# Second layer's router: row table computed turned, and dummy matmuls in TensorE's idle time

### What does this kernel compute?

```python
    def _L1_ffn_ref(hidden, router_w, expert_bias, gate_w, up_w, down_w, shared_gate_w, shared_up_w, shared_down_w):
        ...
        logits = flat @ router_w.T
        scores = jnp.sqrt(jax.nn.softplus(logits))
        _, idx = jax.lax.top_k(scores + expert_bias, K)
        topv = jnp.take_along_axis(scores, idx, axis=1)
        topv = topv / (topv.sum(axis=-1, keepdims=True) + 1e-20)
        probs = jnp.zeros((T, E), flat.dtype).at[jnp.arange(T)[:, None], idx].set(topv)

        def body(acc, xs):
            wg, wu, wd, p = xs
            return (acc + p[:, None] * _clamped_swiglu(flat, wg, wu, wd), None)
        out, _ = jax.lax.scan(body, jnp.zeros_like(flat), (gate_w, up_w, down_w, probs.T))
        out = out + _clamped_swiglu(flat, shared_gate_w, shared_up_w, shared_down_w)
        return out.reshape(Bb, Ss, Dd)
```

### Which lines change?

The four steps of `rows_of` in the second layer become `columns_of`: the 64 columns of tile one-hots are the stationary operand and the 128 columns of place one-hots the moving one, so that the table comes out turned, 64 rows by 128 columns. ScalarE copies it from PSUM to SBUF, and TensorE transposes it back into the bank where VectorE reads it. Eight dummy matmuls are added behind the second layer's logits and 24 behind the semaphore that says the softplus is done; the dummies behind `place_choices` go from 10 to 12. The first layer keeps `rows_of`.

```diff
-WARM_TILES = 10
+WARM_TILES = 12
...
+        columns_bank = bank[2][:, 0:P]
...
+        columns = later(P)[0:2 * F1.packed, :]
...
             nc.scalar.activation(at_tile_flat[:, 0:n1], at_one_flat[:, 0:n1], ACT.Copy, scale=place_in_tile).then_inc(placed, 1)
+            act.wait_ge(columns_psum, 1)
+            nc.scalar.copy(columns, columns_bank[0:2 * F1.packed, :]).then_inc(columns_kept, 1)
             pairs(F1)
...
-                if F.f and g == 0:
-                    pe.wait_ge(placed, 1)
                 pe.wait_ge(at_ready[F.f], g + 1)
...
+            def columns_of(g):
+
+                m, n = F1.packed, F1.chosen * NT
+                both = at_tile_flat[:, 0:2 * m * n].rearrange("p (w i) -> p w i", w=2 * m)
+                if g == 0:
+                    pe.wait_ge(placed, 1)
+                pe.wait_ge(at_ready[1], g + 1)
+                for t in range(NT):
+                    i = NT * g + t
+                    ins = mm(columns_bank[0:2 * m, :], both[:, :, i], at_pos[:, g, :, t], i == 0, i == n - 1)
+                if g == F1.chosen - 1:
+                    ins.then_inc(columns_psum, 1)
+
+            def turn_columns():
+
+                m = F1.packed
+                pe.wait_ge(columns_kept, 1)
+                turn(row_bank[:, 0:2 * m], columns, ident[0:2 * m, 0:2 * m]).then_inc(rows_psum, 1)
...
+            keep_busy(8, 3)
             pe.wait_ge(softplus_ready, 2)
+            keep_busy(24, 3)
             place_choices(F1)
             keep_busy(WARM_TILES)
             for g in range(F1.chosen):
-                rows_of(F1, g)
+                columns_of(g)
+            turn_columns()
             keep_busy(2)
             end_pairs(F1)
```

More of the change, by code:

```diff
@@ L350, in program @@
         rows_psum = sem("rows_psum")
+        columns_psum = sem("columns_psum")
+        columns_kept = sem("columns_kept")
         tokens_known = sem("tokens_known")
```

### What did one profiled run look like?

How to read it: one execution, slowest core, us unless ns; L and a number is a source line. 1 busy time by engine, 2 the same in 40 slices (tenths; PEclk the granted TensorE clock), 3 DMA queues, 4 the chain that set the end, 5 groups by cost and what they waited for, 6 DMA issues and landing times.

```text
span 343.7 us, 6120 instructions
## 1 busy us (share of the span) xinstructions
PE 302.0 (88%) x1590; PEld 242.3 (70%) x1590; DVE 230.6 (67%) x793; ACT 182.7 (53%) x544; POOL 120.5 (35%) x136
## 2 busy tenths in 40 slices
PE   1994758799979999999989448999999999989995
PEld 1783646598857777778767425688888778868874
DVE  4899998938363333333488577478888878778665
ACT  3768847582235545555166701477677467665310
POOL 1114233600344324434023001765552066656400
PEclk9998765999999999999999858799999999999999
DMA  8893000398322111112995100332221022222396
GB/s 246 258 414 147 0 0 3 97 389 325 114 71 77 46 42 52 63 63 69 381 435 218 61 0 9 101 103 83 76 82 44 0 76 80 93 93 78 98 375 216
DMA packets 15312, 44.51 MB, mean 129 GB/s; under 512 B 3120, under 2 KB 9520, under 8 KB 14640
## 3 DMA queue, kind: packets, MB, share of 16 engines
q1 hardware_dynamic: 9200, 30.67, 23.5%
q0 software_dynamic: 4608, 12.59, 11.6%
q10 hardware_dynamic: 1472, 0.87, 1.0%
HBM read 34.68 MB, written 9.44 MB: 128 GB/s over the span
## 4 chain that ended last, share of the span: by engine, by line
PE 70%; DVE 13%; DMA 6%; issue 3%; POOL 3%; ACT 2%; SPq 1%; DVEq 0%; ACTq 0%; POOLq 0%
PE bank L1437 55%; PE bank L1434 12%; DMA space<-results 3%; PE bank L1686 2%; DMA space<-in_ctxt 2%; PE bank L1757 1%; POOL xr L525 1%; DVE space L935 1%; DVE amq L889 1%; SPq L439 1%; DMA space<-ln_rows,token_i 1%; DVE space L973 1%; DVE stats L864 1%; DMA results<-space,result_i 1%; ACT ln L556 1%
## 5 line engine op out<-in xcount | busy, mean ns | idle before, releaser
L1437 PE MATMUL bank<-space 128*128 (+4 forms) x650 | 158.4, 384 | 2.8 <-DVE space L966 1.4
L1437 PEld LDWEIGHTS bank<-space 128*128 128x128 f32 (+1 forms) x650 | 109.8, 185 | 26.7 <-issue 2.8
L486 POOL DMA_INDIRECT space<-ln_rows,token_i x48 | 45.7, 952 | 79.1 <-PE bank L1434 30.1
L1272 DVE SCALAR_TENSOR_TENSOR space<-space,keep,bank 128x256 f32 x86 | 41.3, 480 | 40.1 <-PE bank L1437 24.3
L493 POOL DMA_INDIRECT results<-space,result_i x48 | 46.7, 973 | 54.7 <-DVE space L1272 54.4
L1434 PE MATMUL bank<-cst,space 128*128 128x128 f32 (+1 forms) x285 | 54.2, 286 | 13.2 <-DMA space<-in_ctxt 7.0
L1434 PEld LDWEIGHTS bank<-cst,space 128*128 128x128 f32 (+1 forms) x285 | 38.4, 147 | 25.6 <-issue 11.2
L704 ACT ACTIVATE space<-space 128x128 f32<-128x128 f32 x71 | 22.1, 311 | 39.9 <-DVE space L1292 39.9
L1292 DVE TENSOR_SCALAR space<-bank 128x256 f32<-128x256 f32 x71 | 30.2, 425 | 12.5 <-PE bank L1437 9.6
L661 ACT COPY space<-space 128x256 f32 x84 | 34.7, 413 | 0.1
L710 ACT COPY space<-bank 128x128 f32<-128x128 f32 (+1 forms) x86 | 24.8, 288 | 18.5 <-PE bank L1434 18.1
(11 more groups left out here) (201 smaller groups left out, 392.9 us busy)
## 6 DMA issues: line engine op xcount, KB each, us to landing
space<-in_w SPq DMA_DIRECT2D x1, 6528.0 KB, 20.3
space<-in_w SPq DMA_DIRECT2D x1, 6144.0 KB, 20.3
space<-results SPq DMA_DIRECT2D x8, 512.0 KB, 7.4
space<-in_gu SPq DMA_DIRECT2D x1, 3520.0 KB, 11.2
ln_rows<-ln SPq DMA_DIRECT2D x8, 256.0 KB, 10.8
space<-results SPq DMA_DIRECT2D x8, 256.0 KB, 4.9
space<-in_dn0a SPq DMA_DIRECT2D x1, 1408.0 KB, 14.2
xr<-in_x SPq DMA_DIRECT2D x4, 256.0 KB, 5.8
```

The source lines that it names most:

```text
L486: nc.gpsimd.indirect_dma_start(xg[:, j % RING, :], None, ln_rows[f], bass.IndirectOffsetOnAxis(ap=token_i[:, j:j + 1], axis=0)).then_inc(i ...
L1272: nc.vector.scalar_tensor_tensor(out_tile, out_tile, keep[:, s:s + 1], bank[6 + s % 2][:, 0:D], ALU.mult, ALU.add).then_inc(t_y[f], 1)
L1437: return nc.tensor.matmul(dst, lhsT, rhs, start=start, stop=stop)
```

### How long did it take before?

| | |
|---|---|
| time, median of 3 runs | 345.95 us (344.57 to 347.55) |
| profiled execution | 345.53 us, span 343.7 us |
| busy share: PE, PEld, DVE, ACT, POOL | 88%, 70%, 67%, 53%, 35% |
| chain that ended last | PE 70%, DVE 13%, DMA 6% |

### Faster or slower?

Change in run time: +1.4%.

| | before | after |
|---|---|---|
| time, median of 4 runs each | 346.09 us (344.57 to 347.55) | 350.86 us (350.00 to 351.69) |
| span of the profiled execution | 343.7 us | 348.9 us |
| ratio after / before | | 1.0138, 95% interval 1.0105 to 1.0172 |

The kernel became slower by 4.8 us; a gain of about 1.15 us was forecast (from the 345.95 us known then to 344.8 us, range 343.0 to 346.5).

The account below looks back on a forecast made before the run. Bound there by a chain of VectorE work, short TensorE steps, 32 row-table matmuls and the gather; 0.65 + 1.05 - 0.75, about 0.95 us less, perhaps 0.2 more, gave 344.8 us, range 343.0 to 346.5.

Parts of the forecast that it names:

- 0.085 us for a turned matmul: Row table: 32 turned matmuls at an estimated 0.085 us each, 2.8 us in all instead of 3.82, gaining about 1.05 us.
- The round trip: After the row table: ScalarE's copy, the transposition and their hand-overs are new in the chain, costing about 0.75 us.
- The clock ahead of the router: Nine matmuls of place_choices: dummies hold the clock, so they take about 0.8 us instead of 1.45, gaining 0.65 us.
- a better clock behind: Behind the changed stretch: a better clock perhaps saves another 0.2 us.
- The strongest way to slower: Row table: clock falls or dummies outlast the wait; turned matmuls gain nothing or lose 1 us; kernel about 347.2 us.

### Why was the prediction wrong?

**The main cause.** The change streams twice as many spread columns: both one-hot operands lie with gaps between their columns, and turning the product makes the one with 128 columns the moving one. In the kernel before, a matmul streamed 64 columns 64 bytes apart past the array; after it, 128 columns 16 bytes apart. At both spacings a moving column costs about 1.85 ns, so the 32 matmuls went from 3.83 to 7.59 us in the chain. With only the turned table and no new dummies the kernel took 350.9 us, as with the whole change. In a run with sets of 16 matmuls at full clock, 128 moving columns took 0.234 us at 16 bytes apart, about 0.125 at 8 and 0.064 at 2 or 4, with the same packed stationary operand.

**The term that failed: 0.085 us for a turned matmul, a gain of 1.05 us.** This was the estimate for the turned form with half as many stationary columns and twice as many moving ones. It measured 0.237 us, a loss of 3.76 us. The estimate counted columns loaded against columns moving and mentioned the layout without pricing it. The row of before already held the price: 0.119 us for 64 moving columns at full clock is 1.86 ns a column, four times the 0.42 ns at which the contiguous dummies stream (0.215 us for 512). The moving columns had to be a suspect, and turning the product doubles them. By itself that row fits a slow weight load as well (the loads were busy for all of the 2 us from 208 to 210 us); the sets tell the two apart, as the same 128 stationary columns with 64 packed moving ones took 0.06 to 0.07 us instead of 0.12. The Trainium skill, "SBUF — State Buffer" (the note on cachelines in its section "Door 1: The DMA port swizzle (why `[64,N]` ≈ `[32,N]`)"), says that SBUF has 16-byte lines and that each access which crosses to a new one pays. The measured sets agree in kind: 16 and 64 bytes cost the same per column, 8 bytes about half. The same note of the Trainium skill holds that two hits on a line are enough for full bandwidth. Here they are not, as 8 bytes apart (two columns in 16 bytes, if the lines lie that way) took about 0.125 us where 4 bytes took 0.064, and the measurement decides.

**Even with the moving operand packed, this form had nothing to win.** The narrow stationary operand keeps its 64 columns 64 bytes apart, and that alone holds a matmul at 0.12 us, what a matmul took before. With 128 stationary columns 16 bytes apart and 64 packed moving ones a matmul took 0.06 to 0.07. The wide load was never the limit, so halving it could not help. The Trainium skill, "TensorE: Matmul & The Clock Gate", section "Weight-path perf modes — Fast Weight Load (FWL) and DoubleRow", says that a fast load by four parallel chunks applies to weights of exactly 128 columns that are not fp32. No run here shows whether that is why the narrow load is the slower one: the pair (128 columns at 0.07, 64 at 0.12) differs in the spacing too, and 64 stationary columns that were packed took 0.064.

**The round trip: 0.75 us forecast, 0.72 measured.** ScalarE's copy took 0.27 us, the transposition 0.38 at half clock, the rest is hand-overs. That step was right.

**The clock ahead of the router: 0.65 us forecast, 0.53 measured.** The nine matmuls went from 1.45 to 0.92 us, at full clock after about 1.6 us of idle time. With the dummies alone the kernel took 346.5 us beside 346.1, ratio 1.000 (0.9976 to 1.0025): a gain of that size is too small to be seen in the time. The further 0.2 us that the sum hoped for from a better clock behind did not come: in the changed kernel the clock fell at about 210.5 us instead of 212.5 and was back at 1.0 at about 224.2 us instead of 219.3.

**The strongest way to slower named the wrong culprit.** It put a slow row table down to a fallen clock and gave 347.2 us. The clock did fall, at about 210.5 us, but it cost the row table nothing. With the dummies alone the clock fell in the old row table too, which still took 3.83 us. With the turned table alone the clock stayed at 1.0 for its first 4.5 us or so, against 2 us with the whole change, and the 32 matmuls took 7.60 us against 7.59; the kernel took 350.9 us in both.

**Sum by the traces.** 3.76 (row table) + 0.72 (round trip) - 0.53 (place_choices) is 3.95 us. The two medians differ by 4.77, with an interval of 3.6 to 6.0 us (1.05% to 1.72%), which holds it. The profiled executions differ by 5.2 us: 1.2 us of it stand already at the end of the logits, in code that the change does not touch, and a gather that landed late left TensorE idle for 1.0 us near 227 us. Neither showed in the run with the turned table alone, which was as slow: its router began 0.13 us later than before. There the first gathered tile came 4.65 us later than before (222.93 against 218.28 us), which is what the row table, the round trip and that start add up to. The clock came back only near 226.3 us, against 219.3 before. The first 37 gathered matmuls took 8.8 us instead of 7.8, and from there on the expert pairs ran 5.65 us behind, of which 5.1 us is left at the end (348.8 against 343.7 us). So the trace puts about 1 us, more than the 0.8 us left over, on the longer stretch at half clock behind the gather, with a wait of 0.18 us for VectorE in it; no run varied that alone.

**Proof by repair.** With the place one-hots stored packed, the turned matmuls took 4.41 us and the kernel 347.9 us, 3 us less than with the change. VectorE needed 4.62 us instead of 2.49 to write them in that order, and the round trip was still to be paid, so this too stayed slower than before (ratio 1.006, 1.0028 to 1.0091).

### What carries over to other kernels?

Before operands change roles, divide the time of a matmul by its moving columns and compare with a contiguous one at the same clock: here 1.86 against 0.42 ns pointed at the spread of the moving operand. A set of matmuls with one operand changed at a time then shows whether it is that or the weight load. If it is the moving operand, swapping the two raises the limiting count, here from 64 to 128. A layout that suits the engine that writes (tiles innermost, quick on VectorE) may be paid by the one that reads; count both, as the packed form cost VectorE 2.1 us and saved TensorE 3.2.

### What did the runs show of the hardware that was not expected?

- A moving bf16 column that is 16 or 64 bytes from the next costs about 1.85 ns, and the time of such a matmul is the same at the granted clocks 1.0 and 0.5: 3.83 us for 32 with the clock at 1.0 throughout and with a fall to 0.5 in it; 7.60 and 7.59 us for the 32 turned ones with the fall 4.5 and 2 us into them.
- Moving columns 4 bytes apart were as quick as adjacent ones (0.064 us for 128); 8 bytes apart took about 0.125.
- 64 stationary columns 64 bytes apart held a matmul at 0.12 us, 128 stationary columns 16 bytes apart at 0.07 or less.
- Dummies that kept TensorE busy until about 1.6 us ahead of the work kept the clock at 1.0 for it, but a later stretch lost it all the same: at about 209.1 us with the dummies alone, against 212.5 in the kernel before.
